# Vision tower on one core: token and projection stages merged, row sums taken from the products, direct key and query copies, four buffers for weight pieces

## The chip, the core and the metric

The kernel runs on one core of one Trainium2 chip. Its time is the device time of a whole execution, in microseconds (us). The engines are TensorE (PE: matrix products, and PEld for its weight loads), VectorE (DVE), ScalarE (ACT), GpSimd (POOL) and SyncE (SP), which here only issues transfers. All of them run side by side, each through its own list of instructions, and wait for one another by semaphores.

## What is computed

64 images are cut into 36 patches of 768 values. The patches go through a layer norm, a projection to 256 and a second layer norm; a class token and a position table are added. Then come one attention layer and one layer of eight experts, of which each token uses two. Cut to what matters:

```python
z = layernorm(patches) @ W_proj + b_proj           # 64 x 36 x 768 -> 256
h = concat(cls_token, layernorm(z)) + pos_emb      # 64 x 37 x 256
x = layernorm(h)
ct_q, ct_kv = x @ Wd_q + b, x @ Wd_kv + b          # 128 each
query = heads(ct_q @ Wu_q + b) + heads(rope(ct_q @ Wq_r + b))   # 16 heads of 16
key   = heads(ct_kv @ Wu_k + b) + heads(rope(x @ Wk_r + b))
value = heads(ct_kv @ Wu_v + b)
h = h + softmax(query @ key.T / scale) @ value @ Wo + bo
x = layernorm(h)
probs = softmax(x @ Wr + br); the two largest, divided by their sum, are the weights c
y_e = layernorm(x + (gelu(x @ Wi_e + b) * sigmoid(x @ Wg_e + b)) @ Wo_e + b) * gamma_e + beta_e
out = h + sum over the two experts of c * y_e
```

## The kernel before

All lines are those of the kernel before. Everything is float32; each engine has one list of instructions, so the order in which it does its work is the order in which the code is written.

**Tokens** (lines named phase1). 22 groups of three images (111 rows) go through in 11 pairs, with four more steps that drain the pipeline, so 15 steps. For each pair ACT issues the loads of the patches twice, as rows (x_in) and as columns (xT), into two buffers each. PE multiplies xT by the scaled projection matrix w_scaled (L1313, 12 products, into banks 2 and 3). ACT reads the rows twice: a copy with a running sum (L669, into x_sum, for the mean) and a square with a running sum (L678, for the variance). DVE turns the sums into a shift (L900), works out the reciprocal deviations in small operations (L894 to L912) and applies them (L897, L916, L921); the statistics of the next norm follow (L926 to L938). Three and four steps later ACT writes the normed rows x1 (L688), PE turns them (L1306), and ACT copies them to x1T (L694; the trace calls x1T "work").

**Projections** (phase2). The 22 groups are regrouped into six chunks of 407 columns, each one image of each group of one half. Each chunk is ten units on PE, one bank each: two products with wd (L1343, latents), two with wk on the tokens (L1348), two with wk on the latent (L1352), four with wq (L1355). ACT writes the latents to ctq (L722) and latT (L726, three copies side by side). DVE applies the rotation (rot, L974 to L984) in two halves, keys and queries, and POOL writes the two halves of the result to turned (L554, L556), which has 64 partitions for each pair of head halves. The attention wants another arrangement: 32 partitions of an image (a head's 16 numbers twice), heads along the row. For this SP writes turned to a DRAM tensor, relay (L391, two transfers for keys and two for queries of each chunk), and reads it back as keys (L405, two transfers onto 16 partitions each) and as queries (L400, one onto 32 partitions). All transfers of SP stand in one queue.

**Attention** (phase3). 22 groups, a software pipeline: scores (L1380), softmax (ACT L764; DVE the maximum and the sums, POOL the multiplication by the reciprocal sum, L583), turned probabilities (L1390), values from latT (L1407), the product with the values (L1417), output (L1426), then the norm of the result and its turned form x2T (ACT L752), which the router uses (L1370). POOL adds the bias to the residual (L577).

**Expert weights in pieces.** The weights of six of the eight experts are split into a rounded part and a remainder, 36 pieces of 128 x 1024 numbers, while the stages above run. For each piece SP loads it (L364, raw_part), ACT rounds it (L664, hi_part), POOL subtracts in place (L541, two instructions), SP stores both (L368, L370). raw_part and hi_part have two buffers each. Eleven pieces are done in the token stage, three in the projections, 22 in the attention. In SP's list the load of piece q stands ahead of the stores of piece q-1, and it waits for the store of piece q-2.

**Routing and experts.** After the attention the tokens are sorted into 44 slots of 128 rows (slot table on PE, L1471, on DVE L1154 and L1158; the list of codes L1185 to L1189). Four slots are gathered ahead by POOL (L644). Two experts whose weights were loaded directly are split late: the last remainders are worked out by POOL (L593, 16 instructions of 128 x 512). PE first runs ten priming products (L1478), then each slot: turn (L1488), up products (L1508 to L1510), gate times up on DVE (L1205, hid), turn (L1517), down products (L1526 to L1528).

## Time and profile before

| | us |
|---|---|
| runs, three | 904.03, 900.66, 899.66 |
| median | 900.66 |
| the profiled execution, its own time | 905.65 |
| span of the profiled execution | 903.9 |
| setup, up to the first token product | 0 to 25.6 |
| token stage, up to the first projection product | 25.6 to 143.7 |
| projections, up to the last transfer from relay being issued | 143.7 to 212.3 |
| attention, from the first scores product | 206.7 to about 400 |
| routing | about 400 to 439 |
| expert slots | 439 to 904 |

The mean granted clock of TensorE was 0.925 of full speed. The rows below are from this one execution, and their times are microseconds from the start of its span. In rows of single instructions the columns are: start, length, engine, line, operation, output<-input, shapes and, in brackets, how long the engine had been idle before and what released it. L266 and L273 are helpers in which engines wait.

### The profile page before, as it was taken

The numbers are of one execution on the slowest core, as the hardware profiler recorded it, in microseconds if no ns is written. First come the engines' busy times: TensorE is split into PE (matmuls) and PEld (weight loads), VectorE is DVE, ScalarE is ACT, GpSimd is POOL, SyncE is SP. The second block draws the span as 40 slices with busy tenths as digits, with TensorE's granted clock in tenths as the row PEclk, the third lists the DMA queues.
The fourth block names the chain that finished last, engine by engine and source line by source line (L and its number), as shares of the span: only waits on it lengthen the run. The fifth ranks groups of instructions, "written<-read, shape, count | busy, mean of one in ns | idle before, by whom it ended". The sixth has DMA issues, their size and how long they took to land.

```text
span 903.9 us, 16975 instructions
## 1 busy us (share of the span) xinstructions
PE 763.4 (84%) x4298; PEld 635.8 (70%) x4299; DVE 586.2 (65%) x1566; ACT 483.1 (53%) x988; POOL 407.5 (45%) x434
## 2 busy tenths in 40 slices
PE   2876727994879899889589999999799999999992
PEld 2654514553778788866378888888698888888881
DVE  0577784672557877789356776667567667667772
ACT  2466632322667667645345565565455655655640
POOL 5022232543645546510924555555355455445543
PEclk9998866996899999988889999999999999999996
DMA  9578761998667667776059471473712111851111
GB/s 312 154 241 291 268 216 68 288 250 218 213 224 242 215 235 245 236 287 219 25 238 350 141 276 31 120 283 80 294 41 30 30 25 30 333 174 31 31 13 17
DMA packets 54412, 158.53 MB, mean 175 GB/s; under 512 B 9972, under 2 KB 28532, under 8 KB 47940
## 3 DMA queue, kind: packets, MB, share of 16 engines
q1 hardware_dynamic: 42900, 130.94, 42.2%
q0 software_dynamic: 8448, 11.72, 7.4%
q10 hardware_dynamic: 2992, 15.07, 5.2%
q8 instruction: 26, 0.43, 0.2%
q14 instruction: 46, 0.38, 0.1%
HBM read 104.00 MB, written 53.71 MB: 174 GB/s over the span
## 4 chain that ended last, share of the span: by engine, by line
PE 63%; DMA 17%; DVE 8%; issue 4%; POOL 3%; ACT 3%; SPq 1%; ACTq 0%; DVEq 0%; POOLq 0%
PE banks L1508 9%; PE banks L1510 9%; PE banks L1509 9%; DMA weight_lo<-raw_part 7%; DMA raw_part<-expert_weights 6%; PE banks L1526 5%; PE banks L1527 4%; PE banks L1528 4%; PE banks L1517 4%; PE banks L1313 3%; POOL raw_part L541 2%; PE banks L1343 2%; PE banks L1348 2%; DMA const<-consts 2%; PE banks L1355 2%
## 5 line engine op out<-in xcount | busy, mean ns | idle before, releaser
L1508 PE MATMUL banks<-up_sb,xsT_hi 128*128 x352 | 144.3, 410 | 9.4 <-DVE xsT_lo L1200 4.3
L840 ACT ACTIVATE hid<-banks 128x512 f32<-128x512 f32 x88 | 52.8, 599 | 174.7 <-PE banks L1510 174.7
L541 POOL TENSOR_TENSOR raw_part<-raw_part,hi_part 128x512 fp32r<-128x512 f32 x72 | 90.2, 1273 | 123.8 <-ACT hi_part L664 123.7
L1510 PE MATMUL banks<-up_sb,xsT_lo 128*128 x352 | 139.4, 396 | 0.0
L1509 PE MATMUL banks<-up_sb,xsT_hi 128*128 x352 | 139.0, 395 | 0.0
L1205 DVE SCALAR_TENSOR_TENSOR hid<-gate_sb,hid 128x512 f32<-128x512 f32 x88 | 85.1, 967 | 80.9 <-ACT gate_sb L841 79.9
L1526 PE MATMUL banks<-down_sb,hidT_hi 128*128 x352 | 104.7, 298 | 3.2 <-DVE hidT_lo L1210 3.2
L1527 PE MATMUL banks<-down_sb,hidT_hi 128*128 x352 | 101.0, 287 | 0.0
L1528 PE MATMUL banks<-down_sb,hidT_lo 128*128 x352 | 100.8, 286 | 0.0
L637 POOL DMA_INDIRECT out<-y_out,x_token x44 | 70.4, 1599 | 36.7 <-POOL y_out L634 34.0
L629 POOL TENSOR_TENSOR y_norm<-y_norm,down_sb 128x256 f32<-128x256 f32 x44 | 32.3, 735 | 120.7 <-DVE y_norm L1249 120.6
L1508 PEld LDWEIGHTS banks<-up_sb,xsT_hi 128*128 128x128 f32 x352 | 67.3, 191 | 22.1 <-issue 10.7
L1510 PEld LDWEIGHTS banks<-up_sb,xsT_lo 128*128 128x128 f32 x352 | 66.9, 190 | 15.1
L1509 PEld LDWEIGHTS banks<-up_sb,xsT_hi 128*128 128x128 f32 x352 | 67.4, 192 | 11.2
L664 ACT ACTIVATE hi_part<-raw_part 128x1024 fp32r<-128x1024 f32 x36 | 38.0, 1056 | 64.9 <-DMA raw_part<-expert_weights 64.9
L1526 PEld LDWEIGHTS banks<-down_sb,hidT_hi 128*128 128x128 f32 x352 | 68.7, 195 | 3.5 <-issue 3.4
L1527 PEld LDWEIGHTS banks<-down_sb,hidT_hi 128*128 128x128 f32 x352 | 68.9, 196 | 0.0
L1528 PEld LDWEIGHTS banks<-down_sb,hidT_lo 128*128 128x128 f32 x352 | 68.8, 195 | 0.0
L1313 PE MATMUL banks<-w_scaled,xT 128*111 128x256 f32 x264 | 64.3, 405 | 4.6 <-DMA xT<-patch_cols 2.6
L1517 PE MATMUL banks<-const,hid 128*128 128x128 f32 x352 | 53.7, 276 | 12.8 <-DVE hid L1205 12.8
L1313 PEld LDWEIGHTS banks<-w_scaled,xT 128*111 128x111 f32 x264 | 49.5, 191 | 17.3 <-DMA xT<-patch_cols 3.0
L1517 PEld LDWEIGHTS banks<-const,hid 128*128 128x128 f32 x352 | 44.2, 142 | 24.8 <-DVE hid L1205 8.6
(212 smaller groups left out, 1783.4 us busy)
## 6 DMA issues: line engine op xcount, KB each, us to landing
raw_part<-expert_weights SPq DMA_DIRECT2D x36, 512.0 KB, 4.7
weight_hi<-hi_part SPq DMA_DIRECT2D x36, 512.0 KB, 5.6
weight_lo<-raw_part SPq DMA_DIRECT2D x36, 512.0 KB, 6.3
up_sb<-weight_hi SPq DMA_DIRECT2D x12, 1024.0 KB, 8.1
up_sb<-weight_lo SPq DMA_DIRECT2D x12, 1024.0 KB, 10.4
up_sb<-expert_rows SPq DMA_DIRECT2D x8, 1024.0 KB, 13.9
x_in<-patch_rows ACTq DMA_DIRECT2D x11, 672.0 KB, 6.4
xT<-patch_cols ACTq DMA_DIRECT2D x11, 666.0 KB, 7.8
```

The source lines that it names most:

```text
L541: ins = pool.tensor_tensor(part.bitcast(f32r), part, hi_part[:, q % 2, i * 512:(i + 1) * 512].bitcast(f32), ALU.subtract)
L637: pool.indirect_dma_start(out=out, out_offset=bass.IndirectOffsetOnAxis(ap=x_token[:, buf, :], axis=0), in_=y_out[:, par, :], in_offset=No ...
L840: A(hid[:, c, :], bank[2 * c][:, :], ACT.Gelu).then_inc(S["gelu_c"], 1)
L1205: v.scalar_tensor_tensor(hid[:, c, :], gate_sb[:, c, :], 1.0, hid[:, c, :], ALU.add, ALU.mult).then_inc(S["hid_ready"], 1)
L1313: ins = mm(bank[2 + par][0:ROWS, i * DIM:(i + 1) * DIM], xT[:, par, i, k, :], w_scaled[:, k, :], start=(k == 0), stop=(k == 5))
L1508: mm(dst, xsT[0][:, par, k, :], up_weight(e, t, 0, at, 512), start=False, stop=True, skip_group_check=True)
L1509: mm(dst, xsT[0][:, par, k, :], up_weight(e, t, 1, at, 512), start=False, stop=True, skip_group_check=True)
L1510: ins = mm(dst, xsT[1][:, par, k, :], up_weight(e, t, 0, at, 512), start=False, stop=True, skip_group_check=True)
L1517: ins = tr(bank[4 + c][:, k * 128:(k + 1) * 128], hid[:, c, k * 128:(k + 1) * 128], ident)
L1526: mm(y_bank, hidT[0][:, par, k, :], down_weight(e, 0, k * DIM, DIM), start=False, stop=True, skip_group_check=True)
L1527: mm(y_bank, hidT[0][:, par, k, :], down_weight(e, 1, k * DIM, DIM), start=False, stop=True, skip_group_check=True)
L1528: ins = mm(y_bank, hidT[1][:, par, k, :], down_weight(e, 0, k * DIM, DIM), start=False, stop=True, skip_group_check=True)
```

## The change

It has seven parts, and the expert slots themselves are as before.

1. **Buffers of the pieces.** raw_part has four buffers, hi_part three. In SP's list a piece's load stands three pieces ahead of its stores. Nine pieces are done in the token stage, eight in the projections, 19 in the attention.
2. **Row sums.** w_scaled gets a 257th column of ones, so the product of xT gives the sum of each row in its last column; the copies of L669 are gone, and DVE reads the sum from PSUM after z. The products go to four banks in turn. x_in and xT have three buffers. Within a step ACT rounds its piece and issues xT and the squares in another order; on DVE h comes ahead of z; POOL's subtraction waits for h.
3. **Setup.** cols_pack and w_proj are loaded first, consts last; PE's first products use a tile of ones that POOL sets, in place of one in consts. The two small products for bias and router (L1322, L1324) move into token step 3.
4. **Drain and projections together.** The four turns that drained the token stage stand between the units of the first two chunks, with a table of banks (unit_bank), and DVE's rotation of the first half chunk stands ahead of its last token step.
5. **No relay.** SP copies turned to keys and queries from SBUF to SBUF, four transfers for each half chunk, 48 in all, each from 64 partitions onto eight (8 x 8 x 407 numbers, 101.75 KB). turned's buffers wait for these. SP waits for the last x1T ahead of the pieces of the projections and of the copies.
6. **latT once.** ACT writes the latent once; POOL widens it to three copies for each group (lat_wide, 128 x 333) one step ahead of the values product, which waits for it. In the attention ACT does x2T ahead of the query blocks, and SP's output stores come a step later.
7. **Late remainders and priming.** The four remainders of L593 go to DVE, 128 x 2048 each, three ahead of the first slot's xsT_lo and one behind it. Of the ten priming products two are left, ahead of the slot table.

```diff
-PARTS_TOKENS, PARTS_PROJECT = 11, 3
+RAW_BUFFERS, HI_BUFFERS = 4, 3
-PROJECT_PARTS = {1: 11, 2: 12, 4: 13}
+PROJECT_PARTS = {0: (9,), 1: (10,), 2: (11, 12), 3: (13,), 4: (14, 15), 5: (16,)}
+X_AHEAD = 3
+ZCOLS = DIM + 1
...
+            def parts(q):
+                store_part(q)
+                load_part(q + RAW_BUFFERS - 1)
...
             sp.wait_ge(S["keys_zeroed"], 1)
+            sp.wait_ge(S["x1T_ready"], PAIRS)
...
-                    to = relay[m * PAIR_ROWS + hp * 16:m * PAIR_ROWS + hp * 16 + 16, :].rearrange("(h d) (p c) -> (d p) h c", h=2, p=HEAD_PAIRS)
-                    sp.dma_start(to, turned[hp * 64:hp * 64 + 64, m % 2, :, :]).then_inc(S[f"relay_out{m % 2}"], 16)
+                    for h in range(2):
+                        rows = slice(at + hp * 16 + h * 8, at + hp * 16 + h * 8 + 8)
+                        to = queries[rows, :, here] if q else keys[rows, :, hp, here]
+                        sp.dma_start(to, turned[hp * 64:hp * 64 + 64, q, h, :]).then_inc(S[f"moved{q}"], 16)
...
+            def unit_bank(n):
+                return (6, 7, 2, 3, 0, 1)[n % 6] if n < 2 * UNITS else (4, 5, 2, 3, 0, 1, 6, 7)[(n - 2 * UNITS) % 8]
...
+            turn_tokens(PAIRS - 4)
+            units_from_tokens(0)
+            turn_tokens(PAIRS - 3)
+            units_from_latents(0)
+            turn_tokens(PAIRS - 2)
+            units_from_tokens(1)
+            turn_tokens(PAIRS - 1)
+            units_from_latents(1)
...
+            lower_first(0, 2)
+            lower_first(1, 0)
+            lower_first(1, 1)
...
             split_x(0, 0)
+            lower_first(1, 2)
```

SP, where the first chunk's turned halves leave. Before (L391, L405 and L400 are the relay, L364 to L370 a piece):

```order
L391 DMA relay<-turned 64x2x407 x4
L364 DMA raw_part<-expert_weights 128x1024
L368 DMA weight_hi<-hi_part 128x1024
L370 DMA weight_lo<-raw_part 128x1024
L405 DMA keys<-relay 16x8x407 x2
L391 DMA relay<-turned 64x2x407 x2
L400 DMA queries<-relay 32x8x407
```

The same place now:

```order
L395 DMA weight_hi<-hi_part 128x1024
L397 DMA weight_lo<-raw_part 128x1024
L389 DMA raw_part<-expert_weights 128x1024
L429 DMA keys<-turned 8x8x407 x4
L429 DMA queries<-turned 8x8x407 x4
```

The way out and the way back have become one transfer each onto eight partitions, a chunk has one or two pieces where it had none or one, and a piece's load stands behind its stores.

PE, from the last token products (L1313 before, L1349 after) through the first chunk. Before:

```order
L1313 MATMUL banks1<-w_scaled,xT 111x256 x12
L1306 MATMUL banks2<-const,x1 128x3x37 x16
L1322 MATMUL banks3<-wvo_sb,colb 111x256 x2
L1324 MATMUL banks3<-wr_sb,const 128x8 x2
L1343 MATMUL banks0<-work,wd_sb 128x407 x4
L1348 MATMUL banks1<-work,wk_sb 128x407 x4
L1352 MATMUL banks2<-latT,wk_sb 128x407 x2
L1355 MATMUL banks3<-ctq,wq_sb 128x407 x2
```

After:

```order
L1349 MATMUL banks0<-w_scaled,xT 111x257 x12
L1359 MATMUL banks2<-const,x1 128x3x37 x8
L1389 MATMUL banks3<-work,wd_sb 128x407 x4
L1394 MATMUL banks1<-work,wk_sb 128x407 x4
L1359 MATMUL banks2<-const,x1 128x3x37 x4
L1401 MATMUL banks0<-latT,wk_sb 128x407 x2
L1404 MATMUL banks3<-ctq,wq_sb 128x407 x2
L1404 MATMUL banks1<-ctq,wq_sb 128x407 x2
```

The 16 turns that stood in a row are spread between the units (L1389 to L1404), and the two small products (L1322, L1324) are gone from here.

DVE, from the last code to the first slot's gate. Before:

```order
L1185 SCALAR_TENSOR_TENSOR code<-code,smap_sum 1x43
L1187 TENSOR_SCALAR code<-code 1x1
L1189 CAST slot_code<-code 1x44
L1200 TENSOR_TENSOR xsT_lo<-banks,xsT_hi 128x256
L1205 SCALAR_TENSOR_TENSOR hid<-gate_sb,hid 128x512
```

After:

```order
L1223 CAST slot_code<-code 1x44
L1235 TENSOR_TENSOR down_sb<-down_sb 128x2048
L1235 TENSOR_TENSOR up_sb<-up_sb 128x2048 x2
L1244 TENSOR_TENSOR xsT_lo<-banks,xsT_hi 128x256
L1235 TENSOR_TENSOR down_sb<-down_sb 128x2048
L1249 SCALAR_TENSOR_TENSOR hid<-gate_sb,hid 128x512
```

The three remainders stand ahead of the first xsT_lo and the fourth ahead of the first gate product; POOL's 16 instructions of L593 are gone from its list.

## Rows read from the trace of the kernel before

**Rows 1.** The page, busy time and share of the span of each engine.

```profile
PE 763.4 (84%) x4298; PEld 635.8 (70%) x4299; DVE 586.2 (65%) x1566; ACT 483.1 (53%) x988; POOL 407.5 (45%) x434
```

**Rows 2.** Busy time by stretches: tokens, projections, attention; last columns: granted clock, DMA share, GB/s.

```profile
16.00:116.00 100.00, 75.86 (x320) 58.42 (x320) 65.85 (x216) 63.05 (x137) 17.47 (x14) 0.91 0.75 246
...
165.00:205.00 40.00, 39.55 (x116) 21.49 (x114) 29.01 (x53) 11.59 (x19) 23.02 (x24) 1.00 0.99 279
...
227.00:400.00 173.00, 152.12 (x1101) 138.20 (x1100) 123.47 (x299) 116.70 (x253) 90.94 (x84) 0.94 0.69 232
```

**Rows 3.** The chain that ended last, in the token stage (start, length, what).

```profile
65.73 8.11 DMA weight_lo<-raw_part
...
73.85 8.44 DMA raw_part<-expert_weights
...
83.58 2.50 POOL raw_part L541 x2
```

**Rows 4.** Single instructions of the setup and of the token stage's end.

```profile
16.39 4.68 PE L1290 MATMUL banks<-wproj_sb,colb 128*111 128x256 f32 x12 [16.39 <-DMA const<-consts]
...
25.63 1.61 PE L1313 MATMUL banks<-w_scaled,xT 128*111 128x256 f32 x6 [1.96 <-DVE w_scaled L943]
...
107.41 7.77 PE L1313 MATMUL banks<-w_scaled,xT 128*111 128x256 f32 x24
```

**Rows 5.** Two lines' own views: duration ns min/median/max, first and last start.

```profile
L669 ACT ACTIVATE x_in<-x_in x22: 826/829/844, 18.6 to 107.7; 111x768 f32<-111x768 f32 x22
```

```profile
L904 DVE TENSOR_TENSOR ln_t<-ln_r x15: 166/1072/1095, 26.9 to 140.1; 111x6 f32<-111x6 f32 x15
```

**Rows 6.** The chain that ended last, projections: their first unit and one later chunk.

```profile
143.69 5.77 PE banks L1343 x8
...
185.36 2.74 PE banks L1343 x8
188.10 2.73 PE banks L1348 x8
190.83 1.39 PE banks L1352 x4
192.22 2.73 PE banks L1355 x8
```

**Rows 7.** Busy time by short stretches: keys<-relay, queries<-relay and a piece alone in flight.

```profile
204.25:206.00 1.75, 0.30 (x1) 0.00 (x0) 1.75 (x4) 0.83 (x2) 1.17 (x2) 1.00 1.10 128
208.25:209.50 1.25, 1.25 (x6) 1.06 (x6) 0.63 (x1) 0.00 (x0) 0.20 (x2) 0.50 1.02 219
...
217.25:220.25 3.00, 0.00 (x0) 0.00 (x0) 0.00 (x0) 0.36 (x1) 0.00 (x0) 0.50 0.99 399
```

**Rows 8.** DMA issues: queue, operation, count, KB each, median us from issue to landing.

```profile
keys<-relay SPq DMA_DIRECT2D x12, 203.5 KB, 6.0
...
wproj_sb<-w_proj SPq DMA_DIRECT2D x1, 768.0 KB, 12.5
```

**Rows 9.** Single instructions of POOL, SP and PE at the attention's start.

```profile
212.39 0.26 POOL L570 MEMSET v_blocks<- 111x192 f32 x1 [3.94 <-DMA relay<-turned]
```

```profile
212.30 0.54 SPq L400 DMA_DIRECT2D queries<-relay  x1
```

```profile
225.47 1.18 POOL L583 TENSOR_TENSOR work<-work,inv_sum 111x592 f32<-111x592 f32 x1 [1.89 <-DVE inv_sum L1048]
```

**Rows 10.** Waits of the attention stretch, us in total, times, longest.

```profile
ACT hi_part L664 <- DMA raw_part<-expert_weights: 34.1, 19, 13.3
```

**Rows 11.** Scores products of PE: the steps' starts (second, sixth, seventh, last).

```profile
222.32 1.55 PE L1380 MATMUL banks<-keys,q_blocks 96*111 96x74 f32 x7 [10.88 <-issue]
```

```profile
259.12 1.76 PE L1380 MATMUL banks<-keys,q_blocks 96*111 96x74 f32 x16
...
265.72 1.47 PE L1380 MATMUL banks<-keys,q_blocks 96*111 96x74 f32 x13
```

```profile
383.83 1.37 PE L1380 MATMUL banks<-keys,q_blocks 96*111 96x74 f32 x12
```

**Rows 12.** Single instructions of routing and of the first expert slot.

```profile
416.80 2.18 DVE L1154 TENSOR_TENSOR slot_tokens<-slot_tokens,const 111x1936 fp32r<-111x1936 f32 x1
...
427.56 7.31 PE L1478 MATMUL banks<-const 128*128 128x512 f32 x10
...
439.37 0.50 PE L1508 MATMUL banks<-up_sb,xsT_hi 128*128 x1 [4.28 <-DVE xsT_lo L1200]
...
445.13 9.91 DVE L1205 SCALAR_TENSOR_TENSOR hid<-gate_sb,hid 128x512 f32<-128x512 f32 x1 [6.01 <-ACT gate_sb L841]
```

More of the change, by code:

```diff
@@ L416, in _ @@
+            for c in range(CHUNKS):
+                mine = PROJECT_PARTS[c]
+                parts(mine[0])
+                move_turned(2 * c)
+                for q in mine[1:]:
+                    parts(q)
+                move_turned(2 * c + 1)
             sp.wait_ge(S["zeroed"], 1)
@@ L647, in _ @@
                 pool.tensor_copy(x_token[:, j, :], slot_token[:, j:j + 1]).then_inc(S["token_c"], 1)
-            lower_first(0, 2)
-            for which in range(3):
-                lower_first(1, which)
             slot_groups(pool, group, tail=8)
@@ new lines, in rope_half @@
+                v.scalar_tensor_tensor(t[0], even_c, b[2], t[0], ALU.add, ALU.add).then_inc(S["rope_c"], 1)
+                need(v, "rope_ps", 8 * c + 4 * q + 4)
+                need(v, "rope_c", 6 * m + 4)
+                v.scalar_tensor_tensor(t[3], odd_c, b[3], t[3], ALU.add, ALU.add).then_inc(S["rope_c"], 1)
+            for s in range(PAIRS + 2):
+                phase1(s)
+                if s == 5:
+                    bias_and_router()
+            v.wait_ge(S["late_loaded"], 16 * 4)
@@ L989, in _ @@
+            rope_half(0, 0)
+            phase1(PAIRS + 2)
+            rope_half(0, 1)
+            for c in range(1, CHUNKS):
+                rope_half(c, 0)
+                rope_half(c, 1)
             third = cst(C_THIRD, ROWS)
@@ L1464, in _ @@
                 rest_of(n)
+            pe.wait_ge(S["in_slot_c"], 1)
+            for i in range(2):
+                ins = mm(bank[i][:, :], ident, const[:, 0:512], start=True, stop=True)
+            ins.then_inc(S["primed"], 1)
             pe.wait_ge(S["tokens_in"], 1)
```

479 lines of the change are left out of this document (243 added, 236 removed).

## The prediction

> **What bounds the kernel now.** I read the page first [rows 1]: no engine is busy for the whole span, so the stages have different limits and each must be read alone. The busy times by stretches [rows 2] give those limits. In the tokens (16 to 116 us) PE is busy for 76 of 100 us, DVE 66, ACT 63, and the DMA engines are at 0.75 with 246 GB/s: nobody is full, so a loop of waits sets the pace. The chain of that stretch [rows 3] names it: the store of a remainder (8.1 us), the load of the next piece into the freed buffer (8.4), the rounding on ACT (1.06), the subtraction (2.5), the store again. This loop of a two-buffer pool goes round once in two token steps and holds up ACT, and by ACT the norms. In the projections PE is busy for 39.6 of 40 us and a chunk takes 9.6 us [rows 2, 6]; that stretch is PE's. In the attention PE has 152 of 173 us [rows 2], yet ACT waited 34.1 us in total for loads of pieces [rows 10], and the scores products show what that does: from the second to the last of them [rows 11] there are 161.5 us for 20 steps, 8.08 each, while a step without such a wait took 6.60 (259.12 to 265.72). The expert slots from 439 us on are not touched.
>
> The profiled execution had 905.65 us, 5.0 above the median of 900.66. The sum is made against 905.65 and the 5.0 is taken off at the end.
>
> **The change part by part.**
>
> *Setup.* PE's first products wait for consts, at 16.39 [rows 4]; afterwards they need only w_proj, which landed 12.5 us after its issue with other transfers beside it [rows 8], and a little less when it is near the head of the queue: 11.8. From the first product to the first token product there are 9.24 us (16.39 to 25.63, [rows 4]), which stay. So the tokens start at about 21, 4.6 earlier. The row of ones costs one column in 257.
>
> *Tokens.* Gone from ACT: 22 copies of 0.83 us [rows 5] with a read of 0.19 each, 22.4 us of its 63. ACT then has 3.7 us a step. DVE has 65.85/11 = 6.0 us a step [rows 2], of which L904 and the like, stretched from 0.17 to 1.07 us while POOL works [rows 5], are a part that only shifts: POOL now starts behind h. So DVE with about 6.2 us a step becomes the bound: 21 + 11 x 6.2 + 5 for the first fill = 94. Transfers: 11 x 1.34 MB of patches, about 14 MB for nine pieces, some 3 MB of constants, 31 MB; at the 279 GB/s of [rows 2] 111 us, at the 399 GB/s of a piece alone [rows 7] 78 us, and I take 330, near their middle: 94. Both say that the last token product ends near **95** (88 to 103) where it ended at 115.2 [rows 4]. The piece loop no longer binds: with three pieces in advance the loop of [rows 3] has four buffers to go round.
>
> *Projections.* They began at 143.7 [rows 6], after four drain steps that were almost empty of PE work. The drain's turns now lie between units, so PE would have all six chunks done about 6 x 9.6 + 2.4 for the turns + 6 for waits = 66 us after 95, at 161. If PE set the end, this alone would be worth 40 us. Whether it does, hangs on the copies.
>
> *The copies.* SP now waits for the last x1T, as long after the last token product as DVE, ACT and PE need for the drain; before, 28.5 us passed from 115.2 to 143.7, of which the two small products and their bias took the last 5, so I take 23.5: SP reaches them at 118.5. There are 48 transfers of 101.75 KB onto eight partitions. No row shows such a one. The nearest: onto 16 partitions the rate was 128 GB/s at a DMA share of 1.1, so nothing else was in flight; onto 32 partitions 219; onto 128 partitions 399 [rows 7]. The rate falls with the number of partitions written, from 32 to 16 by 0.58. Taking half of 128 for eight partitions (64 to 67 GB/s) gives about 1.55 us for one and **74 us** for 48. The bounds: at the rate of 32 partitions, if the four copies of a half chunk run side by side, 0.52 us each, 25 us; and, with the share of 1.10 taken out of the 128 (116, half of it 58 GB/s), 1.79 us each, 86 us. I take 74, since the two keys transfers of a chunk, which also went onto different partitions, ran at 128 together and not at twice that. Between the copies stand eight pieces with three transfers of 0.5 MB, at 399 GB/s 1.3 us each: 31 us. All of it is one queue at a share near 1, so it adds: 105 us, and the copies end at 118.5 + 105 + 2 = **225.5**, against 212.3 for the last issue towards queries [rows 9]. PE, DVE and POOL wait for turned's two buffers and fall in behind SP.
>
> A page of the Trainium skill bears on this, "SBUF — State Buffer", section "Door 1: The DMA port swizzle": four partitions share one of 16 ports of about 27 GB/s. The trace agrees (128 and 219 GB/s for 16 and 32 partitions, where it gives 109 and 218). By it eight partitions would have 54 GB/s, an estimate of 1.9 us for a copy, 92 us for 48, and a sum of 895 on the median.
>
> *Attention, start.* POOL's memset behind the relay came at 212.39, and the first multiplication of probabilities ended at 226.65 [rows 9], 14.3 later, since ACT stood behind the load of a piece (13.3 us, the longest wait of [rows 10]). The load is now three pieces ahead, so only scores, softmax and sums remain, 6.8 us: 225.5 + 6.8 = 232.3, **+5.7** against before. What that piece's load was worth is in this.
>
> *Attention, steps.* 19 pieces instead of 22, with loads in advance: the waits of [rows 10] go. Next late is PE with 6.6 us a step, plus 0.3 for steps with a norm in them: 6.9. 20 x (8.08 - 6.9) = 23.6, less 3.6 for the clock (0.94 in this stretch, [rows 2]), which falls after a wait and will not stay away: **-20** (-12 to -26). POOL's widening of latT, 333 columns, is unknown; L583 has 592 columns in 1.18 us [rows 9], so 0.4 to 1.2 us of POOL, which has 91 of 173 us [rows 2], so nothing. ACT's latT written once is off PE's path, and nothing too. The move of x2T ahead of the query blocks takes one wait of PE away, within the range.
>
> *Late.* The fifth of [rows 12] is the striking one: a gate product of 0.69 us took 9.91 because POOL's eight subtractions ran beside it, and the slot stood. On DVE these are four instructions; one of 1936 columns took 2.18 [rows 12], so 2.3 each. Three stand ahead of the first slot, 6.9 us, behind the last code, which lies some 8 us ahead of the first up product (439.37), a time that the priming products (7.31 us) and the gather cover. With those gone the first slot can start when DVE is ready, at about the same 439.6. The stall goes: **-9** (-6 to -10).
>
> A second section of that page of the Trainium skill, "Who interferes with whom", says that DVE and POOL lock each other out for a whole instruction at the shared port. The trace agrees with L904 and L1205; the sum uses only their rows.
>
> *Sum*: +5.7 - 20 - 9 = -23.3, so 882.3, and on the median **877**.
>
> **The rivals.**
>
> *A: the copies are cheap.* Transfers onto different partitions run beside each other at the 219 GB/s of [rows 7]. Then 25 + 31 = 56 us of queue lie beside PE's 66, and PE sets the end: its last product at 161, rotation and last copy some 6, first probabilities at about 173, 54 earlier. With -20 and -9: -83, on the median **818**. For it: four copies are issued back to back. Against it: the rate of [rows 7] for two of them. Halfway values fill the ground from 830 to 865.
>
> *B: each partition has a fixed rate, and the copies run at the lowest bound*, 1.79 us each: 12 us more than in the forecast, **889**. For it: 219 and 128/1.10 for 32 and 16 partitions are 6.8 and 7.3 GB/s for each partition. Against it: nothing in flight beside them shows in those rows, and with another transfer's packets between theirs the rate may be better. The rule of the Trainium skill's page above is this mechanism, and a little dearer.
>
> *C: slower.* The place is SP's one queue in the projections. Each copy has 64 packets of 1.6 KB, and in the relay a transfer took 6.0 us from issue to landing [rows 8]; the turned buffers wait for landing, four copies a half chunk, 12 times, so an unhidden landing can add to each. From 2.03 us a copy on ((74 + 23.3)/48) the gain is gone. At 2.4 us each (74 + 41 = 115 us) it is +18: **918**.
>
> *D: the attention's steps don't get shorter*, because DMA binds them: 1.57 MB for a piece and 0.22 for outputs are 7.7 us at the 232 GB/s of [rows 2]. Then 20 x 0.4 = 8 in place of 20: **889**. Against it: the share there is 0.69.
>
> **How the numbers follow.** My forecast (866 to 886) has 0.40, A with its middle ground 0.27, B 0.11, C 0.13, D 0.09. The range goes from 815 to 905: half of A's best values and most of C are left out, two in ten. A measurement of this kernel can tell about 0.5%, 4.5 us, from no change, so within 896 to 905 it is the same. Faster: the forecast, A and some two thirds of B and D, 0.80. Same: the rest of B and D and the low end of C, 0.08. Slower: the rest of C, 0.12.
>
> **What the profile of the changed kernel would show.** Tokens: the first token product near 21, the last one ending near 95, no load of a piece in the chain there. Copies: the stretch from 119 to 226 at a DMA share near 1 with 70 to 130 GB/s, PE idle for POOL or for moved buffers, POOL's memset of v_blocks near 225 and waiting for a copy. Under A PE is solid from 95 to 161, under B and C the stretch is longer. Attention: scores 6.6 to 7 us apart, and no wait of ACT for a piece's load. Late: the first gate product at 0.7 us and the first up product near its old distance from the slot table. The forecast is wrong if the copies cost under 1.2 or over 2.0 us each in the queue, or if the last token product ends after 105.

## The result and the profile after

| | us |
|---|---|
| before, four runs beside it | 899.66 to 904.03, median 900.64 |
| changed, four runs | 844.85 to 848.07, median **846.62** |
| ratio | **0.939**, 95% interval 0.936 to 0.942 |
| span of the profiled execution | 844.9 (before 903.9) |

The kernel became 54 us faster. I had forecast 877, 24 us faster, so the sign was right and the size was not: the gain is more than twice what my sum gave. The time lies in my range (815 to 905), between my forecast and rival A (818), in the ground from 830 to 865 that I had given to A's halfway values.

The page's busy times answer to [rows 1]; each engine has a little less work, and PE's share rose from 84 to 88% as the span got shorter:

```profile
PE 742.2 (88%) x4292; PEld 622.2 (74%) x4293; DVE 563.2 (67%) x1565; ACT 456.0 (54%) x931; POOL 401.9 (48%) x440
```

The start of the span, in the chain that ended last (start, length, what):

```profile
1.26 10.81 DMA wproj_sb<-w_proj
...
12.12 4.55 PE banks L1334 x12
16.67 2.61 PE banks L1339 x12
...
19.40 1.77 DVE w_scaled L973
...
21.22 12.38 PE banks L1349 x48
...
47.31 11.60 DMA weight_lo<-raw_part
58.92 13.66 DMA raw_part<-expert_weights
```

The first token product starts at 21.2, where it had started at 25.6 [rows 4]. The last token product starts at 93.3 and lasts to about 93.7, where before it ended at 115.2. The last stretches of the same chain, up to the projections and through the copies:

```profile
88.22 5.44 PE banks L1349 x24
...
121.75 1.18 SPq L429
...
124.28 7.54 DMA keys<-turned
...
158.04 8.97 DMA keys<-turned
...
187.59 5.63 DMA queries<-turned
```

The piece loop of [rows 3] is in the token stage's chain once (47.31 to 72.58: the store of a remainder and the load into its buffer); before, it was there four times. I had predicted no load of a piece there. From 121.75 on the chain runs through the copies (L429), not through PE. The end of that stage on POOL, in single instructions, answers to [rows 9]:

```profile
193.33 0.26 POOL L601 MEMSET v_blocks<- 111x192 f32 x1 [6.66 <-DMA queries<-turned]
...
197.49 1.18 POOL L618 TENSOR_TENSOR work<-work,inv_sum 111x592 f32<-111x592 f32 x1
```

Busy time by stretches: tokens, the drain, the copies from their first issue to the last landing, and the attention (columns as in [rows 2]):

```profile
16.00:96.00 80.00, 71.46 (x326) 55.85 (x325) 53.44 (x225) 43.27 (x86) 22.43 (x18) 0.96 1.00 346
96.00:118.00 22.00, 16.73 (x46) 9.02 (x45) 19.02 (x56) 7.55 (x17) 6.38 (x7) 0.84 0.23 81
...
178.00:345.00 167.00, 148.39 (x1106) 136.87 (x1107) 122.20 (x287) 115.93 (x258) 100.96 (x111) 0.91 0.69 229
```

```profile
121.75:193.25 71.50, 46.16 (x139) 25.59 (x137) 34.22 (x60) 16.64 (x24) 36.61 (x37) 0.86 0.79 252
```

In the tokens the DMA engines are now full (share 1.00, 346 GB/s), where they had 0.75 and 246. In the copies they are at 0.79 and PE is busy for 46 of 71.5 us. In the list of waits from 200 to 345 us ACT no longer waits for a piece; the line of [rows 10] has no successor there. The last step's scores products start at 335.36, the second at 196.95 in the chain, so 20 steps took 6.92 us each (8.08 in [rows 11]):

```profile
335.36 0.88 PE L1438 MATMUL banks<-keys,q_blocks 96*111 96x74 f32 x7
```

The late part, single instructions of DVE and PE, answers to [rows 12]:

```profile
383.39 2.29 DVE L1235 TENSOR_TENSOR down_sb<-down_sb 128x2048 fp32r<-128x2048 f32 x1 [0.38 <-DVE slot_code L1223]
385.60 4.49 DVE L1235 TENSOR_TENSOR up_sb<-up_sb 128x2048 fp32r<-128x2048 f32 x2
...
396.60 0.69 DVE L1249 SCALAR_TENSOR_TENSOR hid<-gate_sb,hid 128x512 f32<-128x512 f32 x1 [3.97 <-ACT gate_sb L866]
```

```profile
390.67 0.79 PE L1568 MATMUL banks<-up_sb,xsT_hi 128*128 x1 [4.96 <-DVE xsT_lo L1244]
```

The first gate product takes 0.69 us where it took 9.91. Four marks, the same in both kernels, split the 59.0 us between the spans:

| from mark to mark | before | after | difference | my sum |
|---|---|---|---|---|
| start to the end of the first multiplication of probabilities | 226.65 | 198.67 | **-28.0** | +5.7 |
| to the first up product of the slots | 212.7 | 192.0 | -20.7 | -20 |
| to the end | 464.5 | 454.2 | -10.3 | -9 |

Two of three terms hold. Nearly the whole error is in the first row (33.7 of 35.7 us).

### The profile page after: what moved, and what is told of

Its sections match the earlier page's. It is cut to its first block, busy times and chain, and to the rows that moved or that the text cites. A ratio compares the mean times of both kernels' runs of the same rounds, so it can differ in the third digit from the quotient of the medians.

```text
span 844.9 us, 16981 instructions
## 1 busy us (share of the span) xinstructions
PE 742.2 (88%) x4292; PEld 622.2 (74%) x4293; DVE 563.2 (67%) x1565; ACT 456.0 (54%) x931; POOL 401.9 (48%) x440
## 4 chain that ended last, share of the span: by engine, by line
PE 68%; DMA 11%; DVE 10%; issue 4%; SPq 3%; POOL 1%; ACT 1%; ACTq 0%; DVEq 0%; POOLq 0%
PE banks L1568 9%; PE banks L1570 9%; PE banks L1569 9%; PE banks L1586 5%; PE banks L1587 5%; PE banks L1588 5%; PE banks L1577 4%; PE banks L1438 3%; PE banks L1466 3%; PE banks L1476 3%; PE banks L1349 3%; DMA keys<-turned 3%; SPq L429 2%; PE banks L1485 2%; DMA raw_part<-expert_weights 2%
## 5 line engine op out<-in xcount | busy, mean ns | idle before, releaser
L1249 DVE SCALAR_TENSOR_TENSOR hid<-gate_sb,hid 128x512 f32<-128x512 f32 x88 | 74.1, 842 | 77.1 <-ACT gate_sb L866 76.0
L663 POOL DMA_INDIRECT out<-y_out,x_token x44 | 70.3, 1599 | 36.4 <-POOL y_out L660 34.8
L1349 PE MATMUL banks<-w_scaled,xT 128*111 128x257 f32 x264 | 62.8, 396 | 8.5 <-DVE z_sb L946 6.5
L1349 PEld LDWEIGHTS banks<-w_scaled,xT 128*111 128x111 f32 x264 | 47.5, 183 | 21.9 <-issue 8.1
L1254 DVE SCALAR_TENSOR_TENSOR hidT_lo<-banks,hidT_hi 128x512 fp32r<-128x512 f32 x88 | 60.0, 682 | 0.1
L853 ACT ACTIVATE banks<-up_sb 128x512 f32 x88 | 55.1, 626 | 4.5 <-issue 4.5
```

The costliest lines, as they stand in the source:

```text
L663: pool.indirect_dma_start(out=out, out_offset=bass.IndirectOffsetOnAxis(ap=x_token[:, buf, :], axis=0), in_=y_out[:, par, :], in_offset=No ...
L1249: v.scalar_tensor_tensor(hid[:, c, :], gate_sb[:, c, :], 1.0, hid[:, c, :], ALU.add, ALU.mult).then_inc(S["hid_ready"], 1)
L1254: v.scalar_tensor_tensor(hidT[1][:, par, 4 * c:4 * c + 4, :], bank[4 + c][:, :].rearrange("p (k n) -> p k n", k=4), 0.5, hidT[0][:, par, 4 ...
L1349: ins = mm(bank[2 * par + i][0:ROWS, 0:ZCOLS], xT[:, s % X_AHEAD, i, k, :], w_scaled[:, k, :], start=(k == 0), stop=(k == 5))
```

## The experiments

All times are one run each beside the kernel before, unless an interval is given. On some of the chips the kernel before had medians of 906, so a few us between chips say nothing. The length of a stage within a profile is the safer measure. The first runs had two theories: P, that a copy costs by the partitions it writes, as my sum had it, and I, that it costs SP's issue. Later ones are named where they come. The "copy stage" is the time from the first issue of a copy to POOL's memset of v_blocks, 71.5 us in the changed kernel; it took 71.1 in after_again, and 70.4 and 70.8 in two runs that change other stages, so a difference of one us in it says nothing.

### Copies of half the size

```diff
-                        rows = slice(at + hp * 16 + h * 8, at + hp * 16 + h * 8 + 8)
+                        for d in range(0, 8, 4):
+                            rows = slice(at + hp * 16 + h * 8 + d, at + hp * 16 + h * 8 + d + 4)
...
-                        sp.dma_start(to, turned[hp * 64:hp * 64 + 64, q, h, :])
+                            sp.dma_start(to, turned[hp * 64 + d * 8:hp * 64 + d * 8 + 32, q, h, :])
```

> The changed kernel with each of its 48 copies cut in two, each half onto four partitions (96 copies of 50.9 KB). Theory P (my prediction's: a copy costs by the number of partitions it writes, 1.55 us for eight): four partitions take half the rate, so a half copy costs the same 1.55 us and 48 more of them put some 74 us on the changed kernel's 847: about 920. Theory I (a copy costs SP's issue, 0.6 us, and its packets run beside): 48 more issues are 30 us of SP, of which some falls into its present waits: 860 to 877. Under I the first copies land no later for each issue than now.

865.1 us, 18 more; the copy stage took 90.9. Theory P in its plain form (a copy onto four partitions costs as much as one onto eight) is out by 55 us. What SP's issue costs was still open.

### The relay put back

```diff
-                        sp.dma_start(to, turned[hp * 64:hp * 64 + 64, q, h, :])
+                    to = relay[...].rearrange("(h d) (p c) -> (d p) h c", h=2, p=HEAD_PAIRS)
+                    sp.dma_start(to, turned[hp * 64:hp * 64 + 64, q, :, :])
...
+                load_turned(2 * c)
```

> The changed kernel with the round trip through DRAM put back in place of the direct copies, all else as changed. Theory P: the direct copies are worth nothing or are a loss (74 us for 48 against 24 + 18 transfers of the relay), so 835 to 850. Theory I: the relay's transfers take some 49 us (12 at 128 GB/s, 6 at 219, 24 out) and the eight pieces 31, with the round trip's landing of some 10 at the end, 90 in place of the 71.5 us from the first copy's issue to the last one's landing: 862 to 870.

844.7 us, 2 less than the changed kernel. The stage, in stretches of the relay's kernel:

```profile
118.05:191.20 73.15, 47.62 (x139) 26.36 (x137) 34.23 (x60) 16.65 (x24) 36.69 (x38) 0.84 0.97 297
```

73.2 us, against 71.5 with direct copies. The direct copies, the part of the change that I took to be the dearest, are worth nothing in either direction. The relay fills all DMA engines (0.97, 297 GB/s, since every byte moves twice), the direct copies leave a fifth of their time free, and both take as long. Theory I, which gave 862 to 870, is out. The packets under "Twelve pieces" say why the two come out alike.

### Queries issued by ACT

```diff
-                move_turned(2 * c + 1)
...
                 phase2(c)
+                move_turned(act, 2 * c - 1)
```

> The changed kernel with the 24 copies of queries issued by ACT, the 24 of keys by SP as before. Theory P: the partitions are the bound whoever issues: no change, 845 to 849. Theory I: SP has 2.6 us less to issue a chunk, so a chunk comes down from 11.75 us towards PE's 9.6: up to 6 x 2 = 12 us less, 835 to 840.

856.6 us, 10 more, which neither theory has. The waits of that stretch name the reason (engine, line, waited for; us in total, times, longest):

```profile
ACT ctq L744 <- issue: 34.3, 3, 15.1
```

ACT stands in its own transfers' issue while PE waits for the latents that ACT should copy. It says nothing on SP's issue as a bound, but that a second queue on an engine with work in the stage costs more than it frees.

### Fewer pieces beside the copies

```diff
-PROJECT_PARTS = {0: (9,), 1: (10,), 2: (11, 12), 3: (13,), 4: (14, 15), 5: (16,)}
-PARTS_BEFORE = 17
+PROJECT_PARTS = {0: (9,), 1: (), 2: (10,), 3: (), 4: (11,), 5: ()}
+PARTS_BEFORE = 12
```

> The changed kernel with three pieces of weights in the projections in place of eight, and 24 in the attention in place of 19. Both theories: the projections get shorter until PE binds them at 9.6 us a chunk, 12 us less; P says that the chunks without a piece still take 8 x 1.55 = 12.4 us, so only 0 to 4 us less. The attention pays nothing if its DMA share of 0.69 has room for five more pieces, and up to 5 x 3.9 = 20 us if not. So I: 835 if there is room, 855 if not; P: 843 to 867.

871.3 us, 25 more. The surprise is in the copy stage: with five pieces less, 7.8 MB, it did not get shorter but took 78.3 us. Its stretch, and two stretches in which nothing but copies were in flight:

```profile
121.60:199.90 78.30, 47.72 (x139) 26.32 (x137) 34.23 (x60) 12.46 (x19) 24.46 (x27) 0.82 0.62 129
```

```profile
127.00:133.00 6.00, 6.00 (x19) 3.25 (x19) 0.00 (x0) 1.88 (x3) 0.00 (x0) 1.00 0.54 83
178.00:185.00 7.00, 0.00 (x0) 0.00 (x0) 1.57 (x3) 0.00 (x0) 1.75 (x2) 0.50 0.54 93
```

Copies alone go at 83 to 93 GB/s at a share of 0.54: half of the DMA engines are busy and the other half have nothing. That is 1.12 to 1.26 us for one copy, and (78.3 - 3 x 3.9)/48 = 1.39 over the stage, near my 1.55. The rest of the loss came behind it: 3.7 us between the first and the last multiplication of the attention, and 15 from there to the first gate product. In SP's list most of the first experts' weights stand behind the wait for all pieces' stores, and the last piece is now the 24th of the attention; the chain goes that way, through the last piece's store (358.47 to 361.73) and the transfers behind it. Both theories missed the time by 4 us and more, and neither had the stage getting longer.

The share of 0.54 has a rule: the Trainium skill, "DMA: Bandwidth & Descriptors", section "Why a DMA increments its semaphore by 16 and not by 1", says that a transfer uses the largest number of engines, up to 16, that divides the slowest dimension of both sides, here 64 and 8, so eight. The trace agrees (0.54 is half, with a little overlap).

### Wider copies of the queries

The rows of keys and queries change places so that the queries of both head pairs lie on 16 adjacent partitions.

```diff
+                for h in range(2):
+                    if q:
+                        sp.dma_start(queries[at + h * 16:at + h * 16 + 16, :, here], turned[:, q, h, :])
```

> The changed kernel with the rows of keys and queries in another order, so that a half chunk of queries goes in two copies, each from 128 partitions onto 16, in place of four from 64 onto eight (12 in place of 24 copies of queries; keys stay at 24 of eight partitions). Theory E (formed after the first runs: a copy onto eight partitions keeps only half of the DMA engines busy, the share is 0.50 while only copies run, and these eight engines with copies and pieces in turn are the bound of the stage): the queries' packets spread over all engines, a chunk comes from 11.75 us down to PE's 9.6, 835 to 838. Theory L (the bound is the landing time of a copy before its turned buffer is free, whatever the share): no change, 844 to 849.

856.4 us; the stage took 79.6. Two stretches of it, with what the view of packets says of each (of all packets, how many were under 2 KB; a copy's have 1628 bytes, a piece's 4096). First the queries' copies, then the time just behind the next keys' issue:

```profile
142.00:145.00 3.00, 3.00 (x11) 1.62 (x10) 1.72 (x4) 1.68 (x3) 0.00 (x0) 1.00 1.07 90
137.00:139.00 2.00, 0.61 (x1) 0.50 (x2) 1.95 (x4) 0.00 (x0) 1.67 (x3) 0.85 0.52 212
```

```profile
DMA packets 174, 0.27 MB, mean 90 GB/s; under 512 B 21, under 2 KB 165, under 8 KB 174
DMA packets 120, 0.42 MB, mean 212 GB/s; under 512 B 13, under 2 KB 19, under 8 KB 120
```

All 16 engines (1.07) moved 90 GB/s onto 16 partitions, no more than eight engines onto eight. So more engines don't help a transfer onto few partitions: its packets only take longer, and they take the other engines from the pieces. Theory E as I had put it, with a fixed engine time for each byte of a copy, is out here. The second stretch isn't copies: 101 of its 120 packets are a piece's, at half of the engines. Those are the eight that the keys' copies had held back; the other eight had done their half of the piece already and had nothing.

The changed kernel shows the same three phases in each chunk. Here are copies alone, copies on eight engines beside pieces on the other eight, and the pieces' other half alone:

```profile
127.00:128.00 1.00, 1.00 (x5) 0.54 (x4) 0.00 (x0) 0.47 (x1) 0.00 (x0) 1.00 0.50 77
130.00:132.00 2.00, 2.00 (x7) 1.13 (x6) 0.00 (x0) 0.67 (x1) 0.00 (x0) 1.00 1.04 308
134.25:135.25 1.00, 0.82 (x4) 0.20 (x3) 1.00 (x3) 0.00 (x0) 0.40 (x1) 1.00 0.49 201
```

In the last of them 49 of 55 packets are a piece's. So a narrow copy does leave half of the engines to a piece, but the half of the piece that lies on its own eight engines still has to wait for it.

### Four buffers of turned

```diff
-        turned = sb("turned", [128, 2, 2, CHUNK], f32, two)
+        turned = sb("turned", [128, 2, 2, 2, CHUNK], f32, two)
```

> The changed kernel with four buffers of turned in place of two (one more for keys and for queries), so that POOL needn't wait for the copies of the chunk before. Theory E: the eight engines are full already, 843 to 848. Theory L: POOL's 28 us of waits for copies go, PE binds at 9.6 us a chunk, 833 to 838.

844.1 us, the stage 69.2. POOL's waits for copies of the chunk before (27.8 us in the changed kernel) are gone, and the stage lost 2.3. Landing times don't pace it; the transfers do.

### Two buffers for the pieces, in two orders

```diff
-RAW_BUFFERS, HI_BUFFERS = 4, 3
+RAW_BUFFERS, HI_BUFFERS = 2, 2
```

and for the second of them, load_first, also SP's order:

```diff
-                store_part(q)
-                load_part(q + RAW_BUFFERS - 1)
+                load_part(q)
+                if q >= 1:
+                    store_part(q - 1)
```

> The changed kernel with two raw and two hi buffers and the load one piece ahead, all else as changed. By my prediction's step on the attention the steps go back from 6.9 to about 8.1 us: +20, and in the token stage the loop of two buffers costs some 10 to 20 again: 875 to 890. The rival (the steps got shorter because x2T stands ahead of the query blocks): the attention stays at 6.9 and only the token stage pays: 857 to 867.

> The changed kernel with two raw and two hi buffers and SP's order as before: a piece's load ahead of the stores of the piece before it. By my prediction's step: attention steps of 8.1 us again, +20, and the token stage's loop of two buffers, two token steps in 15 to 20 us, +10 to +20: 877 to 890. The rival: with 8 pieces in the projections and 9 in the tokens the buffers matter little, 850 to 860.

With the load behind the stores 956.5 us; with the load ahead of the stores, as before the change, 949.3. Both are over 100 us above the changed kernel and 40 to 50 above the kernel before. All theories had 850 to 890. The second one's stages:

```profile
136.70:283.40 146.70, 58.07 (x140) 31.21 (x140) 33.79 (x59) 13.61 (x20) 36.45 (x37) 0.68 0.59 117
```

```profile
283.44 0.26 POOL L600 MEMSET v_blocks<- 111x192 f32 x1 [12.81 <-DMA queries<-turned]
...
290.55 1.18 POOL L617 TENSOR_TENSOR work<-work,inv_sum 111x592 f32<-111x592 f32 x1 [1.90 <-DVE inv_sum L1081]
```

The tokens end at 110 instead of 93 (17 us), the copy stage takes 146.7 instead of 71.5 (75), and the 21 steps between the first and the last multiplication 152.9 instead of 143.2 (10). By the code each piece in the copy stage is now a round trip through ACT, POOL and the one queue, with the copies queued behind its stores; for 33 of the 146.7 us no packet is in flight at all, and how the rest of the 75 divides I didn't measure. Where the load stands shifts the loss: in two_buffers the last token product comes 38 us later, the copy stage takes 94.9 and the 21 steps 189.4. With the rest of the change in place the four buffers are worth 100 us. That is no price of the buffers alone, as the kernel before lives with two at 900, with three pieces in its projections in place of eight. And in the attention they are only half of the gain: these 21 steps took 163.7 before, 152.9 with two buffers and 143.2 with four. The other half, 10.8, came with the rest (three pieces less there, x2T ahead of the query blocks), which I didn't separate.

### ACT's sums put back

```diff
+                    for i in range(2):
+                        ins = A(here, here, ACT.Copy, accum_out=x_sum[:, par, i:i + 1])
```

> The changed kernel with ACT's two copies with a running sum (2 x 1.02 us for each pair) put back, their result unused. If DVE with 6.2 us a step or the transfers bound the token stage, ACT with 3.7 + 2.04 = 5.7 has room: +0 to 5 us, 847 to 852. If ACT's length in the step counts (the squares end later and DVE waits for them), +2 a step: +22, 869.

850.4 us: the last token product starts 3.8 us later (97.1), for 22.4 us of ACT. The transfers bind the token stage (share 1.00 above), and ACT had room.

### Two pieces in the idle drain, with four buffers of turned

```diff
-PARTS_TOKENS = PAIRS - PART_BEGIN
-PROJECT_PARTS = {0: (9,), 1: (10,), 2: (11, 12), 3: (13,), 4: (14, 15), 5: (16,)}
+PARTS_TOKENS = PAIRS
+PROJECT_PARTS = {0: (), 1: (11,), 2: (12,), 3: (13,), 4: (14, 15), 5: (16,)}
```

> The changed kernel with pieces 9 and 10 moved from the projections ahead of SP's wait for the last x1T, where the DMA share was 0.23 (96 to 118 us), and with four buffers of turned. By the theory that eight DMA engines (copies 37 us and pieces 31 us of them) fill the 71.5 us from the first copy to the last landing, two pieces less take 2 x 3.9 = 8 us off, and 836 to 839 is expected. If something else paces the stage, the time stays at 844 to 848.

843.6 us, a ratio of 0.931 (0.928 to 0.934). The stage took 69.3 us with six pieces, where it took 69.2 with eight: two pieces less are worth nothing.

### The remainders back on POOL

```diff
-            lower_first(0, 2)
-            lower_first(1, 0)
-            lower_first(1, 1)
...
+            for e, which in ((0, 2), (1, 0), (1, 1), (1, 2)):
+                    ins = pool.tensor_tensor(low[:, i * 512:(i + 1) * 512], ...)
```

> The changed kernel with the four late remainders back on POOL in 16 instructions, the two priming products left as changed. By my prediction's step on the late part the first gate product takes 9.9 us again and the slots start 3 to 7 us earlier than with DVE: +3 to +9, so 850 to 856. The rival (the stall came from the priming products' clock, not from POOL): no change, 845 to 849.

857.1 us, 10.3 more in the span. DVE there:

```profile
393.26 14.11 DVE L1247 SCALAR_TENSOR_TENSOR hid<-gate_sb,hid 128x512 f32<-128x512 f32 x1 [6.14 <-ACT gate_sb L873]
```

One gate product of 0.69 us took 14.11 while POOL's L678 ran beside it; the slots start 3.3 us earlier (387.37) and lose it fourfold. The stall is POOL's doing, and the eight priming products that are gone here too have no part in it. It lasts for the whole row of subtractions and not for one of them: POOL's last one ends at 406.80 and the product at 407.37 (before the change 454.49 and 455.04).

### The drain ahead of the projections again

```diff
-            turn_tokens(PAIRS - 4)
-            units_from_tokens(0)
...
+            for p in range(PAIRS - 4, PAIRS):
+                turn_tokens(p)
+            for c in range(CHUNKS):
```

> The changed kernel with the drain of the token stage ahead of all projections, on PE, ACT and DVE alike. The copies cannot start before the last x1T in either, and they pace the stage, so only the time from the last x1T to the first copy grows, by about a chunk's first half: +5 to +9, 852 to 856. The rival (the merge is worth what PE did in the drain, two chunks): +15 to +20, 862 to 867.

> The changed kernel as it is, on the same chip as the version beside it: 846.

> The changed kernel with the drain ahead of the projections (as before the change) and with four buffers of turned. By theory D each of the two is worth nothing or a little, since the copies pace the stage from the last x1T on: 838 to 844, 0.3 to 0.9% under the changed kernel.

drain_apart took 842.6 us. On one chip, with four runs each, the changed kernel then had 845.3 (842.3 to 850.1; ratio 0.933, 0.926 to 0.940) and the version with the drain apart and four buffers of turned 842.4 (838.6 to 848.6; ratio 0.932, 0.924 to 0.940). The merging of the two stages is worth nothing that can be measured: the copies can't start before the last x1T either way, and without it they started no later (118.9 and 121.0, with it 121.75 and 120.5). The lead of either version over the changed kernel isn't shown.

### More copies, onto partitions and onto DRAM

Both add 24 transfers from the same halves of turned, to a place that nothing reads.

```diff
+                            again = queries[spare, :, here] if image == 2 else keys[spare, :, image, here]
+                            sp.dma_start(again, turned[hp * 64:hp * 64 + 64, q, h, :])
```

```diff
+                            again = relay[spare:spare + 8, :].rearrange("r (p c) -> r p c", p=HEAD_PAIRS)
+                            sp.dma_start(again, turned[hp * 64:hp * 64 + 64, q, h, :])
```

> The changed kernel with a second copy behind each of the 24 copies of queries, from the same turned half onto eight partitions that nothing reads (24 more, 72 in all). Theory D (a copy has a price of its own of about 1.45 us, from the eight partitions it writes, and the transfers of pieces run beside it for nothing): +35, about 880. Theory E (the eight engines' time is the bound, 0.77 us for a copy and 3.9 for a piece): +18, about 865. SP's issue alone: +5 to +15.

> The same 24 further copies, from the same halves and in the same 64 packets of 1628 bytes, onto a tensor in DRAM that nothing reads. Theory D: the destination isn't eight partitions, so each costs SP's issue of 0.62 us and some 0.5 us of eight engines: +5 to +13, 852 to 860, and clearly less than onto partitions. Theory E: the same price as onto partitions, +18.

862.8 and 852.6 us; their stages, onto partitions first:

```profile
120.00:209.40 89.40, 49.10 (x139) 26.94 (x137) 34.33 (x60) 16.62 (x24) 36.69 (x37) 0.78 0.76 229
```

```profile
120.60:199.20 78.60, 46.38 (x139) 25.50 (x137) 34.32 (x60) 16.85 (x24) 36.71 (x38) 0.84 0.83 259
```

17.9 us for 24 copies onto eight partitions, **0.75 us each**, and 7.1 for the same packets onto DRAM, 0.30 each. SP issues as many in both, so SP's issue isn't the bound: it would have made them alike. A copy beside pieces costs 0.75, theory E's value (D, of these two texts, has each copy at 1.45 with the pieces free). The 0.30 isn't the price of a DRAM destination alone: with these copies up to 15 packets of copies were in flight (mean over half a microsecond), where the changed kernel has at most 9, so they were spread over all engines and weigh half as much on each.

### Twelve pieces

```diff
+PROJECT_PARTS = {0: (9, 10), 1: (11, 12), 2: (13, 14), 3: (15, 16), 4: (17, 18), 5: (19, 20)}
+PARTS_BEFORE = 21
```

> The changed kernel with twelve pieces in the projections in place of eight, and 15 in the attention in place of 19. If pieces are free beside the copies whatever their number, the stage stays at 71.5 us and the time at 842 to 847. If the eight engines are full at eight pieces (copies and pieces in turn filled 68 of 71.5 us), four more put 4 x 3.9 = 16 us on the stage, of which the attention gives back at most 4 (its steps take 6.9 where PE needs 6.6): 856 to 862.

859.5 us; the stage:

```profile
124.05:206.70 82.65, 50.77 (x139) 27.73 (x137) 34.32 (x60) 19.44 (x27) 44.03 (x43) 0.81 0.90 294
```

11.2 us for four pieces more, 2.8 each, while the five from three to eight had cost nothing. With 48 copies the stage took 78.3 us with three pieces, 69.3 with six, 71.5 and 69.2 with eight, 82.7 with twelve. A stage that takes the larger of two times doesn't fit this: copies alone would need 54 to 60 us and twelve pieces 47, and the stage took 82.7.

The packets in the traces decide it, as they have start, length and size. Below, the lengths of all 1628-byte packets of the stage are added up and divided by the number of engines that a copy runs on, and those of all 4096-byte packets (pieces) by 16. That gives the time in which one engine of those that carry copies is busy with either (us):

| run | one packet of a copy, ns | copies | pieces | both | stage |
|---|---|---|---|---|---|
| changed kernel | 96 | 36.9 | 36.4 | 73.3 | 71.5 |
| three pieces | 166 | 63.7 | 14.7 | 78.3 | 78.3 |
| six pieces, four buffers | 115 | 44.1 | 30.5 | 74.7 | 69.3 |
| eight pieces, four buffers | 94 | 36.0 | 36.4 | 72.4 | 69.2 |
| twelve pieces | 88 | 33.6 | 55.7 | 89.3 | 82.7 |
| 24 copies more, onto partitions | 98 | 56.5 | 38.1 | 94.6 | 89.4 |
| copies of four (four engines) | 75 | 57.5 | 37.5 | 95.0 | 90.9 |
| relay (16 engines) | 98 | 35.4 | 34.5 | 69.9 | 73.2 |

In every row with direct copies the two times add up to the stage, or to at most 8% more, as packets of one engine overlap a little. So nothing is free: those eight (or four) engines carry copies and pieces in turn and are hardly ever idle (in the changed kernel fewer than seven packets are in flight for some 2% of the stage). Queries_wide and the copies onto DRAM mix copies on eight and on 16 engines and are left out. What changes from run to run is the length of a copy's packet. The fewer pieces stand between the copies, the longer it gets, and from three to eight pieces that more than makes up for the pieces' own time. The relay moves the copies' bytes twice, but on all 16 engines, and so loads each as much as the direct copies load their eight (35.4 and 36.9 us).

The packet takes 75 to 80 ns while up to four packets of copies are in flight, 101 with all eight engines at it in the changed kernel, and 172 in the run with three pieces, where this is so for seven tenths of the stage. Why it is 101 in one and 172 in the other isn't shown.

## Why the prediction was wrong

- **What bounds the stages of the kernel before**: right in the main. With two buffers the piece loop holds the tokens (17 us in load_first); in the attention it explains half of the gain.
- **Setup and tokens**: right. Starts at 21.2 (predicted 21), last token product about 93.7 (95). What binds is the transfers (share 1.00), which I had as one of two; that ACT's sums were worth little, as DVE or the transfers would be next, is confirmed by sums_back (3.8 us of 22.4). One round of the piece loop stayed in the chain, which I had excluded.
- **SP reaches the copies** at 121.75 (118.5): right within 3 us.
- **The copies and the pieces, 105 us: the step that failed.** It measured 71.5. The term was 48 x 1.55 = 74 for the copies plus 8 x 3 x 1.3 = 31 for the pieces. The adding was right, for the eight engines on which a copy runs: there the pieces took 36 us and the copies 37. The price of a copy was wrong: 0.77 us between pieces (and 0.75 at the margin in extra_sbuf), half of my 1.55. I had taken it from [rows 7], where nothing else was in flight; with copies nearly alone (three pieces) it is 1.33. The share "near 1" was wrong too (0.79), since a copy holds eight of 16 engines. My own sign of being wrong, a copy under 1.2 us, came true.
- **Attention start**: 5.4 us from the last landing to the end of the first multiplication, predicted 6.8.
- **Attention steps**: 6.92 us, predicted 6.9. The reason was only half right: load_first, with two buffers, keeps half of that gain. The 3.6 us that I took off for the clock are a guess that no run tests.
- **Late part**: -10.3, predicted -9, by the mechanism named; late_on_pool gives it back (+10.3).
- **Rival A** had 0.52 us for a copy (its own rate of 219 GB/s gives 0.48, and 23 us for 48 in place of 25) and PE as what sets the end. The measured 0.77 lies in its halfway ground, but the transfers set the end, and PE idles for 25 of the 71.5 us. **Rival B** had in its "against it" what happened: with another transfer's packets between theirs the copies went faster. Its dearer rate, from the rule of port groups, is confirmed by no run: copies alone went at 83 to 93 GB/s and not at 54 to 58, and I had called 128 and 219 GB/s an agreement with 109 and 218, though the first is 17% above. **Rival C**'s landing waits existed (27.8 us on POOL) and cost 2.3. **Rival D**'s DMA bound in the attention didn't come at 19 pieces.
- What I never priced: the direct copies against the relay (nothing), and the merging of drain and projections, to which I gave a possible 40 us (nothing). Both moved the wait and not the end.

The -28.0 of the first mark is then: the first transfer of a turned half 34.5 us earlier (156.2 to 121.75: the tokens' 21.5 and 13 more between their end and the first copy, of which drain_apart shows that the merging isn't needed for them; the two small products that no longer stand ahead of the projections are a part of it that I didn't separate), the stage from there 15.3 longer (56.2 to 71.5, with eight pieces for three), and 8.9 less behind it, where ACT no longer stands behind the load of a piece.

## What to carry to other kernels

Before adding the times of transfers in one queue, look at how many of the DMA engines each of them uses, and add them for the engine that has the most to carry. Take the price of a transfer from rows in which the same neighbours are in flight: alone, a narrow copy was dearer by three quarters here. A deeper pool of buffers for a background job is worth most in the stage where that job shares a queue with what the critical path needs. A step that is started earlier is worth nothing if the stage's end is set by something that didn't start earlier.

## What the runs showed of the hardware that I had not expected

- Copies between partitions, 64 packets of 1628 bytes onto eight partitions: 83 to 93 GB/s over 6 to 7 us with nothing beside them, at a DMA share of 0.54. By the Trainium skill, "SBUF — State Buffer", section "Door 1: The DMA port swizzle", eight partitions would have about 54 GB/s, an estimate from its 27.2 GB/s for each port; here neighbouring copies go to neighbouring partitions and may overlap, and the measured rate is what counts.
- The same data onto 16 partitions with all engines: 90 GB/s at 1.07. The share says nothing about speed when the partitions bind.
- A transfer that uses eight engines leaves the other eight to a wide one, but the wide one isn't done before its half on the first eight is (134.25 to 135.25 us of the changed kernel: share 0.49, 201 GB/s, nearly all a piece's packets).
- With pieces beside, at the margin: 0.75 us for a copy onto eight partitions, 0.30 for one onto DRAM on all engines.
- A VectorE instruction of 0.69 us stretched to 14.11 by one row of 16 GpSimd subtractions, and ended 0.6 us after the last of them.
- Not settled: why a copy's packet takes 172 ns in one run and 101 in another with as many of them in flight.
